# Transposed rows ahead of V's weights in the load queue, and V's two blocks behind the first score tiles

## What was changed

The first transposed rows go ahead of V's weights in SyncE's queue. TensorE does both blocks of V after the two first score tiles, and the bias row between the two halves of the folded keys. ScalarE copies V's first block after G and makes two of its three pieces of `W1` after the first unit's `nT`, the other just before it. VectorE makes `key_bias` before it copies its half of G, takes V2 and the softmax's scale ahead of the first `W0` quarter, and the second quarter after the first rows' residual.

```diff
--- before.py
+++ after.py
@@ -325,8 +325,8 @@
         def _(sp):
             sp.dma_start(ctx_small_sb[:], ctx_small).then_inc(ctx_in, 16)
             sp.dma_start(wq_sb[:, 1], wq[:, 1]).then_inc(wq_in[1], 16)
+            sp.dma_start(xT_sb[:, 0, 0], xT[:, 0, 0]).then_inc(xT_in[0], 16)
             sp.dma_start(wvT_sb[:], wvT).then_inc(wv_in, 16)
-            sp.dma_start(xT_sb[:, 0, 0], xT[:, 0, 0]).then_inc(xT_in[0], 16)
             sp.dma_start(k0_sb[:], k0).then_inc(k0_in, 16)
             sp.dma_start(xT_sb[:, 0, 1], xT[:, 0, 1]).then_inc(xT_in_second, 16)
             sp.dma_start(k1_sb[:, 0], k1[:, 0]).then_inc(k1_in[0], 16)
@@ -638,18 +638,15 @@
             act.wait_ge(wq_mean_done, KD)
             nc.scalar.activation(wqc[:, 1], wq_sb[:, 1], ACT.Identity,
                                  bias=wq_mean[:, 1, 1:2]).then_inc(wqc_second_done, 1)
-            value_columns(0)
             act.wait_ge(eps_set, 1)
             root(queries, 0)
             act.wait_ge(G_mm, 1)
             nc.scalar.activation(G[:, 0], ps_G[0], ACT.Copy).then_inc(G_done, 1)
+            value_columns(0)
             value_columns(1)
             exponentials(0, [0])
             copy_probsT(0)
             act.wait_ge(weight_scale_done, 1)
-            act.wait_ge(k1_in[0], 16)
-            for k in ACT_PIECES:
-                second_weights_piece(k)
             act.wait_ge(first_aggregated, 1)
             nc.scalar.activation(norms.log[:, 0:1], norms.mean_var[:, 0:1, 1], ACT.Ln,
                                  bias=eps[:]).then_inc(first_log_done, 1)
@@ -662,10 +659,14 @@
             act.wait_ge(norms.log_done, 1)
             nc.scalar.activation(norms.guess[:, 1:2], norms.log[:, 1:2], ACT.Exp,
                                  scale=-0.5).then_inc(norms.guess_done, 1)
+            act.wait_ge(k1_in[0], 16)
+            second_weights_piece(ACT_PIECES[0])
             for k in range(KD):
                 act.wait_ge(first_nT_mm, k + 1)
                 nc.scalar.activation(nT[0][:, k, 0:HALF], ps_first_nT[k], ACT.Identity,
                                      scale=weight_scale[:, 0:1]).then_inc(first_hi_done, 1)
+            for k in ACT_PIECES[1:]:
+                second_weights_piece(k)
             first_unit()
             for c in range(1, UNITS):
                 transformed_unit(c, c + 1 if c + 1 < UNITS else None)
@@ -961,18 +962,18 @@
                                     ALU.add).then_inc(wqc_done, 1)
             dve.wait_ge(x_in[0], 16)
             variance(queries, 0)
+            dve.wait_ge(qb_mm, 1)
+            V.scalar_tensor_tensor(key_bias[:], mask_sb[:], MASKED, ps_qb, ALU.mult, ALU.add).then_inc(key_bias_done, 1)
             dve.wait_ge(G_mm, 2)
             V.tensor_scalar(G[:, 1], ps_G[1], 1.0, None, ALU.mult).then_inc(G_second_done, 1)
             softmax_scale(0)
-            dve.wait_ge(qb_mm, 1)
-            V.scalar_tensor_tensor(key_bias[:], mask_sb[:], MASKED, ps_qb, ALU.mult, ALU.add).then_inc(key_bias_done, 1)
             softmax_max(0, [0])
+            evacuate_V2(0)
+            value_scale(0)
             dve.wait_ge(k0_in, 16)
             subtract_W0(0, 0)
-            evacuate_V2(0)
-            value_scale(0)
+            first_rows()
             subtract_W0(0, 1)
-            first_rows()
             subtract_W0(1, 0)
             subtract_W0(1, 1)
             dve.wait_ge(weight_scale_done, 1)
@@ -1215,8 +1216,6 @@
             for m in range(KD):
                 product(ps_K[m], lambda k: wkT_sb[:, k, m * P:(m + 1) * P],
                         lambda k: ctxT_sb[:, k]).then_inc(K_mm, 1)
-            pe.wait_ge(wv_in, 16)
-            project_V(0)
             for k in range(KD):
                 pe.wait_ge((wqc_done, wqc_second_done)[k], 1)
                 pe.wait_ge(KT_done, k + 1)
@@ -1225,8 +1224,10 @@
                                             start=(k == 0), stop=(k == KD - 1))
                     if k == KD - 1:
                         part.then_inc(G_mm, 1)
-            pe.wait_ge(bq_wide_done, KD)
-            product(ps_qb, lambda k: bq_wide[:, k], lambda k: KT[:, k]).then_inc(qb_mm, 1)
+                if k == 0:
+                    pe.wait_ge(bq_wide_done, KD)
+                    pe.wait_ge(KT_done, KD)
+                    product(ps_qb, lambda k: bq_wide[:, k], lambda k: KT[:, k]).then_inc(qb_mm, 1)
             pe.wait_ge(G_done, 1)
             pe.wait_ge(G_second_done, 1)
             pe.wait_ge(xT_in[0], 16)
@@ -1234,8 +1235,9 @@
                 for k in range(KD):
                     last = query_score(ps_first_scores[i], 0, 0, i, k)
                 last.then_inc(first_scores_mm, 1)
-                if i == 0:
-                    project_V(1)
+            pe.wait_ge(wv_in, 16)
+            for m in range(KD):
+                project_V(m)
             pe.wait_ge(wfc_in, 16)
             pe.wait_ge(VT_done, KD)
             fold_values(0)
```

## What the kernel has to compute

```
h  = layernorm(x)                                   # x: 2 x 1024 x 256
q  = h @ Wq.T + bq;  k, v = split(ctx @ Wk.T + bk)  # ctx: 2 x 77 x 256
p  = softmax(where(mask, -inf, q @ k.T))
x  = x + tanh(g_xattn) * ((p @ v) @ Wfc.T + bfc)
h  = layernorm(x)
h  = relu(s0 * [h, -h] @ (k0 ? 1 : -1)) * 2         # 512 -> 1024
h  = relu(s1 * h @ (k1 ? 1 : -1)) * 2               # 1024 -> 1024
x  = x + tanh(g_ffn) * (s2 * h @ (k2 ? 1 : -1))     # 1024 -> 256
```

## The kernel as it stood

| | |
|---|---|
| median of 3 runs | 193.57 us (193.43 to 194.11) |
| the profiled execution: its own time, its span | 193.95 us, 192.2 us |
| TensorE matmul, busy | 186.3 us (97%) |
| VectorE / ScalarE / GpSimd, busy | 135.8 / 102.3 / 110.5 us |
| TensorE waits for V's weights, then for the first transposed rows | 0.3 us, then 1.0 us |
| transposed rows issued to their queue, first score tile starts | 2.11 us, 9.67 us |
| V's weights issued, first block of V starts | 1.65 us, 6.31 us |
| first byte weights `k0` issued, GpSimd starts on them | 2.59 us, 11.00 us |
| two quarters of `W0` subtracted on VectorE at 17.10 us | 0.76 us together |
| granted TensorE clock in 4 to 26 us | 1.00 (2.4 GHz) |

### Its profile

The page is one execution under the profiler, slowest core; times in us unless marked ns, Lnnn a source line. Parts: engine busy times, 40 slices in busy tenths (PEclk is TensorE's granted clock), DMA queues, the critical chain, the costliest instruction groups (busy, mean ns, idle before and its releaser), DMA issues.

```text
span 192.2 us, 4473 instructions
## 1 busy us (share of the span) xinstructions
PE 186.3 (97%) x1757; PEld 164.8 (86%) x1757; DVE 135.8 (71%) x308; ACT 102.3 (53%) x225; POOL 110.5 (57%) x142
## 2 busy tenths in 40 slices
PE   7799999999999999999999999999999999999994
PEld 2678898888899888988899888988899889899993
DVE  1768985977999889547996599536995675328353
ACT  3655662338967244709877044809875066347260
POOL 2667779978399826704598026704498066315640
PEclk9999999999999999999999999999999999999999
DMA  6999400001000000003000000002000000020001
GB/s 179 345 414 410 196 2 3 2 0 55 3 0 3 0 0 5 0 0 113 0 3 0 0 3 0 0 0 111 3 5 0 0 3 0 0 101 15 0 3 55
DMA packets 4196, 9.77 MB, mean 51 GB/s; under 512 B 464, under 2 KB 1104, under 8 KB 4176
## 3 DMA queue, kind: packets, MB, share of 16 engines
q1 hardware_dynamic: 3600, 8.44, 11.8%
q10 hardware_dynamic: 576, 1.05, 1.6%
HBM read 7.39 MB, written 2.10 MB: 49 GB/s over the span
## 4 chain that ended last, share of the span: by engine, by line
PE 91%; DMA 4%; DVE 1%; ACT 1%; SPq 1%; issue 1%; DVEq 0%
PE hid L1122 45%; PE hid L1108 13%; PE aux L1170 13%; PE hid L1077 7%; DMA xT_sb<-xT 4%; PE aux L1016 4%; PE aux L995 2%; PE aux L1089 2%; PE aux L1028 2%; PE hid L1037 1%; PE aux L1009 1%; PE hid L1188 1%; PE hid L1046 1%; DVE x_sb L834 0%; PE aux L1037 0%
## 5 line engine op out<-in xcount | busy, mean ns | idle before, releaser
L466 POOL TENSOR_TENSOR T_lo<-diff_T,T_hi 128x512 f16<-128x512 f32 x28 | 31.5, 1159 | 11.6 <-ACT T_hi L552 11.6
L476 POOL TENSOR_TENSOR h_lo<-diff_T,h_hi 128x512 f16<-128x512 f32 x20 | 23.1, 1162 | 11.2 <-ACT diff_T L568 11.1
L1122 PE MATMUL hid<-T_hi,S 128*128 128x256 f16 (+1 forms) x192 | 26.2, 259 | 0.0
L1122 PE MATMUL hid<-T_lo,S 128*128 128x256 f16 (+1 forms) x192 | 26.2, 259 | 0.0
L1108 PE MATMUL hid<-nT_lo,W 128*128 128x256 f16 (+1 forms) x128 | 22.0, 259 | 0.0
L1108 PE MATMUL hid<-nT_hi,W 128*128 128x256 f16 (+1 forms) x128 | 22.0, 259 | 0.0
L460 POOL TENSOR_TENSOR h_lo<-r,h_hi 128x512 f16<-128x512 f32 x7 | 8.1, 1158 | 21.5 <-ACT h_hi L573 21.4
L566 ACT ACTIVATE h_hi<-diff_T 128x512 f16<-128x512 f32 x20 | 12.5, 626 | 12.8 <-DVE diff_T L868 12.6
L537 ACT ACTIVATE r<-hid 128x512 f32<-128x512 f32 x14 | 8.3, 590 | 20.6 <-PE hid L1108 20.6
L1122 PEld LDWEIGHTS hid<-T_lo,S 128*128 128x128 f16 x192 | 17.3, 98 | 1.6
L1122 PEld LDWEIGHTS hid<-T_hi,S 128*128 128x128 f16 x192 | 17.3, 98 | 1.6
(11 more groups left out here) (173 smaller groups left out, 436.0 us busy)
## 6 DMA issues: line engine op xcount, KB each, us to landing
out<-x_sb SPq DMA_DIRECT2D x7, 256.0 KB, 2.3
k_sb<-k SPq DMA_DIRECT2D x3, 512.0 KB, 9.2
xT_sb<-xT SPq DMA_DIRECT2D x3, 512.0 KB, 13.2
x_sb<-x SPq DMA_DIRECT2D x3, 512.0 KB, 12.4
xT_sb<-xT SPq DMA_DIRECT2D x2, 256.0 KB, 7.9
wfc_bfc_sb<-wfc_bfc ACTq DMA_DIRECT2D x1, 384.0 KB, 7.7
wkT_sb<-wkT ACTq DMA_DIRECT2D x1, 256.0 KB, 3.8
wvT_sb<-wvT SPq DMA_DIRECT2D x1, 256.0 KB, 4.6
```

Source lines behind the costliest of these rows:

```text
L466: nc.gpsimd.tensor_tensor(lo[group(c, q)], diff[name][group(c, q)], hi[group(c, q)], ALU.subtract).then_inc(operand_lo[name], step_of(c))
L476: nc.gpsimd.tensor_tensor(h2[1][at], total[name][group(c, u)], h2[0][at], ALU.subtract).then_inc(out_lo[name], step_of(c))
L1122: last = nc.tensor.matmul(product_ps(c, name, u)[:, m], weights[:, k, tile * P:(tile + 1) * P], operand[features][i][:, k, 0:width_of(c)], ...
```

## Measured

New time over old: 1.0054, so slower.

The changed kernel took 195.06 us (median of 11 runs, 194.14 to 195.48), beside 193.57 us for the kernel before in the same comparison. The ratio is 1.0054, with a 95% interval of 1.0031 to 1.0076, which is about 1.0 us. The medians differ by 1.49 us, because the changed kernel's times lie in two groups, five from 194.14 to 194.54 and six from 195.06 to 195.48, and its median is the lowest of the upper group. The profiled execution took 194.54 us, so it is of the lower group and shows less than the whole difference.

The account below looks back on a forecast made before the run. A chain over all engines bounds the preamble, then TensorE (97% busy) from about 18 us. The 1.0 us gain given back (sum about +0.05) plus later W1 and W0 delays made +0.1 to +0.4: 193.8 us, range 193.0 to 194.7.

Parts of the forecast that it names:

- The expected loss of 0.1 to 0.4 us: Whole kernel: about +0.05 us at V's copy plus later W1 and W0 delays, together +0.1 to +0.4 us.
- the wait for the transposed rows goes: Preamble, TensorE: its 0.99 us wait disappears, as the rows should land near 6.3 us.
- V then gives back 1.0 us: TensorE before the fold: both V blocks still to do after the scores, so the 1.0 us gain is lost.
- The forecast's step from first score tile to the copy of V's second block: Preamble: score tiles from 8.65 us, V's blocks ending near 10.2 and 10.9, second copy starting near 10.95.
- G is copied by 8.57 us: Preamble: first score tile can then start near 8.65 us instead of 9.67, gaining 1.0 us.
- the forecast's sum: At the copy of V's second block, before the fold: start near 10.95 us against 10.91, about +0.05 us.
- late pieces of W1 and the W0 quarter: Ahead of first rectifier and nT_lo: two pieces (1.47 us) delay the rectifier about 0.35, partly showing; quarter costs about 0.15.
- The step of 0.15 us on VectorE ahead of `nT_lo`: VectorE: one more W0 quarter (0.38 us) ahead of nT_lo, whose wait was 0.36, delays TensorE's second pass about 0.15 us.
- V's weights might land near 11 us: Loads: sharing bandwidth with the byte weights, they put the fold 1.2 us later, time 194.9 us; slower overall had chance 0.11.

## Looking back

### Where the prediction held, and which term failed

The kernels' timelines side by side, in us. G is the query weights folded with the keys, V the values. The columns give the starts of VectorE's statistics of the first rows of x, of TensorE's first score tile, of the fold of V with the output weights, and of the first unit's feed-forward work:

| kernel | x's statistics | first score tile | fold of V | first unit | span |
|---|---|---|---|---|---|
| before | 6.72 | 9.67 | 11.45 | 18.26 | 192.2 |
| changed | 7.16 | 9.06 | 11.84 | 18.68 | 192.8 |
| changed, again | 7.26 | 9.17 | 11.95 | 19.30 | 193.4 |
| changed, ScalarE's copy of G ahead of the statistics' root | 6.86 | 8.60 | 11.36 | 18.20 | 192.3 |
| changed, W1 pieces back | 6.99 | 8.89 | 11.68 | 18.46 | 192.4 |
| changed, W0 quarter back | 7.73 | 9.63 | 12.42 | 19.26 | 193.3 |
| changed, quarter, copy of G and pieces back | 7.87 | 9.43 | 12.19 | 18.97 | 192.9 |
| changed, loads back | 8.57 | 10.48 | 13.26 | 20.10 | 194.2 |
| before, V behind scores | 6.90 | 9.63 | 12.38 | 19.16 | 193.6 |

**Main cause.** V's two blocks behind the score tiles lengthen the way from the first score tile to the fold from 1.78 us to 2.75 to 2.79 us, in every kernel of the table that has them there: one score tile and one block of V more stand on that way. Done alone in the kernel before, this took 195.01 us, a ratio of 1.0059 (1.0039 to 1.0079), against 1.0054 for the whole change. What the earlier transposed rows were to pay it back with came only in part: the first score tile started at 9.06 and 9.17 us in the two traces of the changed kernel, 0.61 and 0.50 us earlier than 9.67, not 1.0. This leaves a loss of 0.39 and 0.50 us at the fold.

The two traces end 0.6 and 1.2 us behind the kernel before in span. About 0.2 us of either is put down to the late pieces of `W1`. In the second, VectorE's first quarter of `W0` met a subtraction on GpSimd and took 1.39 us instead of 0.42, which adds 0.5 us between the fold and the first unit. The measured loss of 1.0 us, the ratio's, lies between the two: V's place less the part gain, the pieces, and what single executions add to that. How often each addition occurs is not known.

**The forecast** was 193.8 us, with a range of 193.0 to 194.7. The measured median of 195.06 us is beyond the range, and the measured ratio makes 194.6 us of 193.57, 0.1 us inside its upper edge. The expected loss of 0.1 to 0.4 us was well short of the measured 1.0, so the range held only by its width and with luck. The loss of 0.54% lies just past the half per cent, for which slower had a chance of only 0.11.

- **That the wait for the transposed rows goes, and that V then gives back 1.0 us**: right. The forecast's step from first score tile to the copy of V's second block, 2.3 us, agrees with the trace (9.06 to 11.31 us).
- **That G is copied by 8.57 us, so that score tiles start at 8.65, a gain of 1.0 us**: this term failed; the start came at 9.06 and 9.17 us. The forecast carried over the time of a trace in which the statistics of x could start at 6.72 us. ScalarE's copy of G stands behind the query statistics' root and VectorE's half behind their variance, so G hangs on the landing of x. In the four kernels of the table that keep both halves of G behind x and don't wait for the transposed rows (changed, W1 pieces back, W0 quarter back, loads back), the score tile starts 1.90 to 1.91 us behind the statistics. With ScalarE's copy of G moved ahead of that root, and x at 6.86 us, the score tile did start at 8.60 us and the fold at 11.36, close to the forecast's sum. With 1.90 and 2.78 us the fold comes 4.68 us behind the statistics, and equals the old 11.45 only if they start by 6.77 us; they started at 6.99 to 8.57. In the kernel before, the transposed rows at 9.67 us hide such lateness up to about 9.67 less 1.90, or 7.77 us.
- **That late pieces of W1 and the W0 quarter cost 0.1 to 0.4 us**: within the size, wrong in its way. The pieces cost about 0.2 us: with them put back the rest behind the first unit's start was 173.94 us instead of 174.12. TensorE did not wait for the rectifiers. Its weight loading waited 0.29 us at 30.59 us for `W1` from GpSimd, which got the second unit's `rstd` late, and 0.17 us with the pieces put back. The step of 0.15 us on VectorE ahead of `nT_lo` did not show: TensorE's first pass moved from 18.26 to 18.68 us and its second, which needs `nT_lo`, from 19.15 to 19.57, both by 0.42 us.
- **That V's weights might land near 11 us**, the forecast's way to a slower end: it did not happen. In the changed kernel's first trace they landed 6.4 us after their issue at 2.11 us, near 8.5 us. In neither of its two traces did TensorE wait for them, and V started right behind the score tiles, at 10.01 and 10.12 us.
- **Not thought of**: the quarter of `W0` was moved into the moment of GpSimd's own `W0` subtraction. In one of two traces of the changed kernel it took 1.39 us instead of 0.42 and made the residual 0.6 us later. With the quarter put back alone the ratio was still 1.0054 (1.0035 to 1.0074), so this is not the main cause.

What stays open is why x's landing spreads, and whether the swapped loads shift it. The statistics of x started at 6.72 and 6.90 us in two traces with the old order of loads, at 8.57 us in a third, and at 6.86 to 7.87 us in six with the new one, so these traces cannot tell. Nor was the kernel before caught with a late x: that it hides one is worked out from its order and the 1.90 us, not seen. The swap of the loads alone, with V at its old place, was not run, so what it gains by itself is not shown.

### What to carry to other kernels

Once a wait is taken away, recompute what ends last from every other input of the same product: here G, which hangs on the load of x, was ready 1.0 us ahead of the transposed rows in the one trace of the kernel before, and with the wait gone it let the product start only 0.5 to 0.6 us earlier. Moving work from ahead of a wait to behind it turns idle time into path length; V's block cost 0 us where TensorE idled for the transposed rows and 1.0 us, with its neighbour, behind them. A place in VectorE's list is also a moment in GpSimd's, so look at both before moving an operation with two inputs in SBUF, the on-chip memory that the engines read.

### What the runs showed of the hardware

The same load of x, 256 KB issued at 1.65 us, let its reader start anywhere from 6.72 to 8.57 us in nine traces of nearly the same program, at a granted clock of 1.00 from 4 to 9 us.

VectorE's small steps can be held until the GpSimd instruction that runs beside them ends. A `scalar_tensor_tensor` of 128x2 values took 1.01 us instead of 0.16 while GpSimd's 128x512 subtraction ran from 11.40 to 12.55 us, and it ended at 12.56. The 128x256 quarter of `W0` took 1.39 us beside a GpSimd subtraction of 1.15 us that had started 0.04 us ahead of it, and 0.42 us where it had started 0.10 us ahead of GpSimd's, which then took 1.32 us. The Trainium skill, "SBUF — State Buffer", section "Who interferes with whom", says that a VectorE instruction with two SBUF inputs contends with a GpSimd instruction that reads SBUF. It says too that issue order decides who blocks; the traces agree, with 1.39 and 0.42 us for the two orders.
